# A transformer block on one core: the setup phase folded into the projection phase, every third off-diagonal step of chunks 2 and 7 summed by DMA, and another order of work in the last chunk

**Profile.** One profiled execution on the slowest core, in us unless ns is written; L12 is line 12 of the kernel. 1 busy time (PEld: TensorE's weight loads), 2 busy tenths in 40 slices (PEclk: granted clock), 3 DMA queues, 4 the chain that ended last, 5 costly groups with the idle time before them and its releaser, 6 DMA issues. The chain is left out here.

```text
span 2870.7 us, 59210 instructions
## 1 busy us (share of the span) xinstructions
PE 2757.2 (96%) x24144; PEld 1332.1 (46%) x24144; DVE 2073.0 (72%) x2198; ACT 1698.8 (59%) x2212; POOL 512.1 (18%) x423
## 2 busy tenths in 40 slices
PE   6999969999999999999999988999999999999997
PEld 3888823333333343333333333454555554555453
DVE  3777759999899989999899876755455555555543
ACT  3667669988989889988989954322222222222221
POOL 2888821221012101221112101000000000000000
PEclk8999979999999999999999999999999999999999
DMA  4344448898577776788567643110101010101000
GB/s 159 102 110 108 113 115 190 179 198 174 136 173 170 167 166 165 165 182 177 137 147 170 135 110 121 59 44 1 45 0 45 0 45 1 45 0 45 1 15 15
DMA packets 217224, 296.46 MB, mean 103 GB/s; under 512 B 96273, under 2 KB 145425, under 8 KB 215441
## 3 DMA queue, kind: packets, MB, share of 16 engines
q0 software_dynamic: 40896, 148.92, 24.5%
q1 hardware_dynamic: 176080, 143.99, 18.1%
HBM read 111.97 MB, written 42.20 MB: 54 GB/s over the span
## 5 line engine op out<-in xcount | busy, mean ns | idle before, releaser
L1029 ACT ACTIVATE squares<-pair_ps 128x1024 f32<-128x1024 f32 (+3 forms) x1152 | 1040.6, 961 | 102.0 <-PE pair_ps L905 95.6
L1216 DVE TENSOR_TENSOR powers<-squares 128x2048 f32<-128x2048 f32 x404 | 906.3, 2284 | 91.4 <-ACT squares L1029 89.3
L925 PE MATMUL pair_ps<-powers,shared 128*32 128x512 f32 (+3 forms) x4608 | 556.7, 558 | 14.5 <-ACT squares L1029 14.5
L944 PE MATMUL pair_ps<-powers,ones 128*32 128x512 f32 (+3 forms) x3552 | 419.6, 547 | 0.0
L1551 ACT ACTIVATE shared<-ring,unscale 128x512 f32<-128x512 f32 x128 | 88.0, 687 | 526.8 <-PE ring L1458 526.8
L905 PE MATMUL pair_ps<-q_stack,shared 128*32 128x512 f16 (+3 forms) x5120 | 357.9, 364 | 5.8 <-ACT squares L1029 3.3
L1472 PE MATMUL y_ps<-w_down,kept 128*128 128x512 f16 x1536 | 340.6, 382 | 10.6 <-DVE kept L1668 10.6
L1628 DVE SCALAR_TENSOR_TENSOR hid<-ring,unscale,shared 128x512 f32<-128x512 f32 x128 | 95.9, 749 | 299.0 <-ACT shared L1551 299.0
L1086 POOL DMA_DIRECT2D power_sum<-powers x216 | 186.6, 921 | 682.1 <-DVE powers L1216 364.0
L905 PEld LDWEIGHTS pair_ps<-q_stack,shared 128*32 128x32 f16 x5120 | 138.9, 97 | 336.6 <-issue 257.5
L905 PE MATMUL pair_ps<-first_q,shared 128*32 128x512 f16 (+3 forms) x4096 | 281.6, 362 | 9.5 <-DVE ones L1099 7.6
(11 more groups left out here) (176 smaller groups left out, 3386.5 us busy)
## 6 DMA issues: line engine op xcount, KB each, us to landing
power_sum<-powers POOLq DMA_DIRECT2D x264, 512.0 KB, 5.8
shared<-qk_scr SPq DMA_DIRECT2D x128, 128.0 KB, 5.2
x_in<-in_x SPq DMA_DIRECT2D x32, 256.0 KB, 2.9
v_scr<-v_out SPq DMA_DIRECT2D x32, 256.0 KB, 2.6
qk_scr<-qk_round SPq DMA_DIRECT2D x32, 256.0 KB, 2.4
qk_scr<-qk_rest SPq DMA_DIRECT2D x32, 256.0 KB, 2.4
first_q<-qk_scr SPq DMA_DIRECT2D x64, 128.0 KB, 3.6
shared<-v_scr SPq DMA_DIRECT2D x32, 256.0 KB, 5.9
```

The costliest lines, as they stand in the source:

```text
L925: mm = pe.matmul(sums_ps(j)[hh * D:(hh + 1) * D, 0, n0:], v_grp[:, i, hh * D:(hh + 1) * D], both(powers, st, POWBUF)[:, hh, n0:], start=(i ...
L944: mm = pe.matmul(sums_ps(j)[hh * D:(hh + 1) * D, 1, n0:], ones[:, :], both(powers, st, POWBUF)[:, hh, n0:], start=(i == 0), stop=(st == ch ...
L1029: act.activation(half(squares, u, SQBUF)[:, :, n0:], score_ps(u)[:, :, n0:], ACT.Square).then_inc(squares_ready, 1)
L1216: dve.tensor_tensor(pw[:, :, :], sq[:, :, :], sq[:, :, :], ALU.mult).then_inc(dve_powers, 1)
```

**Timings so far.**

| what | value |
|---|---|
| time, median of 3 (lowest to highest) | 2870.01 us (2869.87 to 2873.05) |
| the profiled execution: its time / its span | 2872.48 us / 2870.7 us |
| TensorE matmul (PE) busy | 2757.2 us, 96% of the span |
| TensorE weight load (PEld) busy | 1332.1 us, 46% |
| VectorE (DVE) busy | 2073.0 us, 72% |
| ScalarE (ACT) busy | 1698.8 us, 59% |
| GpSimd (POOL) busy | 512.1 us, 18% |
| share of the chain that ended last: PE | 36% |
| the projection, attention and MLP phases begin | at 41 us, at 390 us, between 1690 and 1740 us |

**Task.**

```python
mod = (silu(c) @ wmod).reshape(1, 6, 1, 512)            # c: 1 x 512, wmod: 512 x 3072
sa, ca, ga, sb, cb, gb = (mod[:, n] for n in range(6))
ga, gb = (sign(g) * maximum(abs(g), 0.25) for g in (ga, gb))
h = layernorm(x) * (1 + ca) + sa                         # x: 1 x 4096 x 512
q, k, v = split(h @ w_qkv)                               # w_qkv: 512 x 1536
q, k = (layernorm(rope(t)) * ln_scale + ln_bias for t in (q, k))    # in each head
a = tril(einsum('bhnd,bhmd->bhnm', q, k) ** 4)
att = einsum('bhnm,bhmd->bhnd', a / a.sum(-1), v)
x = x + ga * (att @ w_out)
h = layernorm(x) * (1 + cb) + sb
hid = silu(h @ w_gate) * (h @ w_up)
x = x + gb * (keep_2_of_4(hid) @ w_down)
```

**Patch.** It does four things.

- There is no setup phase any more. The first two modulation rows (for the first layer norm) and the split of w_qkv are done ahead of the first tiles inside the projection phase; w_qkv is loaded and split in three column parts of 1 MB. The other four rows are loaded in steps 2 to 5 of the projection and multiplied by TensorE in its last steps; the gates are clamped by VectorE during the first group of the attention.
- At the end of the projection, the keys and queries of the first two chunks are loaded in four separate steps (before: those of the first chunk, all in one step), and three operations of the last tile go from GpSimd to VectorE.
- In the attention every chunk from 2 on has every third off-diagonal step summed by DMA. Before, chunks 2 and 7 had every fourth.
- In the last MLP chunk TensorE runs the down projection of slice 2 after the last gate and up matmuls, the kept values of slice 3 have a buffer of their own, and the output is stored in four parts.

```diff
@@ projection_phase, before the steps named
+            # sync engine
+                if s == FIRST:
+                    sp.dma_start(c_col[:, :], ...).then_inc(c_loaded, 16)
+                    sp.dma_start(x_in[0][:, :], x_v[0]).then_inc(x_loaded[0], 16)
+                    for n in range(2):
+                        sp.dma_start(mod_early[n][:, :, :], wmod_v[n]).then_inc(early_loaded[n], 16)
+                    sp.dma_start(raw[0][:, :, :], wqkv_v[0]).then_inc(raw_loaded[0], 16)
+                    sp.dma_start(x_in[1][:, :], x_v[1]).then_inc(x_loaded[1], 16)
+                    for c in range(1, 3):
+                        sp.dma_start(raw[c][:, :, :], wqkv_v[c]).then_inc(raw_loaded[c], 16)
...
+                if 2 <= s < 6:
+                    sp.wait_ge(w_split, 3)
+                    sp.dma_start(mod_late[s - 2][:, :, :], wmod_v[LATE[s - 2]]).then_inc(late_loaded, 16)
+                if s == NB - 6:
+                    sp.dma_start(keep["w_out"][:, :]..., ins["w_out"]...).then_inc(w_out_loaded, 16)
+                for c in range(2):
+                    if s == NB - 5 + 2 * c:
+                        load_ahead(c, first_k[c], E, K_PARTS)
+                    if s == NB - 4 + 2 * c:
+                        load_ahead(c, first_q[c], 0, Q_PARTS)
-                if isinstance(s, int) and s == NB - 1:
-                    load_ahead()
+            # tensor engine
+                if s == -1:
+                    pe.wait_ge(silu_done, 2)
+                    for n in range(2):
+                        pe.wait_ge(early_loaded[n], 16)
+                        mod_row(early_ps[:, n, :], mod_early[n]).then_inc(mod_summed, 1)
+                    pe.wait_ge(ident_ready, 2)
+                if s == NB + 1:
+                    pe.wait_ge(parts_ready, NB - 1)
+                    pe.wait_ge(late_loaded, 4 * 16)
+                    for n in range(2):
+                        mod_row(gate_ps[:, n, :], mod_late[n]).then_inc(gates_summed, 1)
+                if s == NB + 2:
+                    pe.wait_ge(hT_ready, NB)
+                    mod_row(late_ps[0], mod_late[2]).then_inc(late_summed, 1)
...
+            steps(pe, step, before)
+            pe.wait_ge(v_ready, NB)
+            mod_row(late_ps[1], mod_late[3]).then_inc(late_summed, 1)
+            # vector engine
+                if s == -1:
+                    dve.wait_ge(ident_ready, 2)
+                    for n in range(2):
+                        dve.wait_ge(mod_summed, n + 1)
+                        pick(n, early_ps[:, n, :], float(n))
+                    split_w(0)
+                if s == 0:
+                    split_w(1)
+                    split_w(2)
...
+                    if final(t):
+                        dve.tensor_tensor(rot[:, :, :], rot_cos[:, :, :], rot_sin[:, :, :], ALU.add).then_inc(rot_ready, 1)
...
+                    if final(t):
+                        dve.tensor_tensor(cent[odd][:, :, :], rot[:, :, :],
+                                          hmean[:, :].unsqueeze(2).broadcast_to([P, QKH, D]), ALU.subtract).then_inc(cent_ready, 1)
...
+            dve.tensor_tensor(qk_rest[(NB - 1) % 2]..., qkT[:, :], qk_round[(NB - 1) % 2]..., ALU.subtract).then_inc(rest_ready, 1)
+            # scalar engine
+                if s == -1:
+                    round_w(0)
+                    act.wait_ge(cols_ready, 2 * KT)
+                if s == 0:
+                    round_w(1)
+                    round_w(2)
@@ attention_phase
         by_dma = [st for st in range(S) if st not in diagonals and
-                  (steps[st][1] % 3 == 1 if 3 <= steps[st][0] < NCH - 1 else steps[st][0] >= 2 and steps[st][1] % 4 == 2)]
+                  steps[st][0] >= 2 and steps[st][1] % 3 == 1]
...
+                    if is_first(g) and (st - CLAMP_AT) % 2 == 0 and 0 <= st - CLAMP_AT < 16:
+                        clamp((st - CLAMP_AT) // 8, (st - CLAMP_AT) // 2 % 4)
@@ mlp_phase
+        def kept_in(c, i):
+            return hT[NCH % 2] if last(c) and i == IC - 1 else kept
...
-            sp.dma_start(out_v[NCH - 1], x_mid[(NCH - 1) % 2][:, :, :]).then_inc(out_stored[(NCH - 1) % 2], 16)
+            for b in range(BPC):
+                sp.wait_ge(out_ready, (NCH - 1) * BPC + b + 1)
+                sp.dma_start(out_v[NCH - 1][:, b, :], x_mid[par][:, b, :]).then_inc(out_stored[par], 16)
...
-                    if i > 0:
+                    if i > 0 and not (last(c) and i == IC - 1):
                         down(c, i - 1)
...
             chunks(pe, chunk)
+            down(NCH - 1, IC - 2)
             down(NCH - 1, IC - 1)
```

More of the change, by code:

```diff
@@ L70, in spare @@
     return keep["shared"][:, 10 * STACK + n * CHUNK:10 * STACK + (n + 1) * CHUNK]
[L73 to L203, removed]
-            dve.wait_ge(bound_step, 4)
-            dve.reciprocal(qk_unit[:, :], qk_power[:, :]).then_inc(bound_step, 1)
-            dve.wait_ge(bound_step, 5)
-            dve.tensor_scalar(keep["qk_scale"][:, :], keep["qk_scale"][:, :], qk_unit[:, :], QK_TOP, ALU.mult, ALU.mult)
-            dve.tensor_scalar(keep["qk_bias"][:, :], keep["qk_bias"][:, :], qk_unit[:, :], QK_TOP, ALU.mult, ALU.mult)
@@ L248, in projection_phase @@
         v_out = [sb(f"v_out{i}", [P, E]) for i in range(2)]
+        c_col = sb("c_col", [P, KT])
+        silu_c = sb("silu_c", [P, KT])
+        silu_wide = sb("silu_wide", [P, KT, P])
+        picked = sb("picked", [P, 2 * KT, P])
+        ln_rows = sb("ln_rows", [P, 2, D])
+        ln_max = sb("ln_max", [P, 2])
+        qk_bound = sb("qk_bound", [P, 1])
+        qk_power = sb("qk_power", [P, 1])
+        qk_unit = sb("qk_unit", [P, 1])
+        mod_early = [mod_rows(keep, n) for n in range(2)]
+        raw = [mod_rows(keep, 2 + c) for c in range(3)]
+        mod_late = [mod_rows(keep, 2 + n) for n in range(4)]
+        LATE = (2, 5, 3, 4)
         xT_ps = pb("xT_ps", [P, KT, P])
@@ L253, in projection_phase @@
         qkT_ps = pb("qkT_ps", [P, QK])
+        early_ps = qkT_ps[:, :].rearrange("p (n e) -> p n e", n=2)
+        gate_ps = qk_ps[0][:, :, :].rearrange("p (n h) d -> p n (h d)", n=2)
+        late_ps = (xT_ps[:, :, :].rearrange("p k n -> p (k n)"), v_ps[:, :])
+        c_loaded = sem("c_loaded")
+        early_loaded = [sem(f"early_loaded{n}") for n in range(2)]
+        raw_loaded = [sem(f"raw_loaded{c}") for c in range(3)]
+        late_loaded = sem("late_loaded")
+        ln_loaded = sem("ln_loaded")
+        ident_ready = sem("ident_ready")
+        eps_ready = sem("eps_ready")
+        silu_done = sem("silu_done")
+        mod_summed = sem("mod_summed")
+        cols_ready = sem("cols_ready")
+        w_rounded = sem("w_rounded")
+        w_split = sem("w_split")
+        bound_step = sem("bound_step")
+        gates_summed = sem("gates_summed")
+        late_summed = sem("late_summed")
         x_loaded = [sem(f"x_loaded{i}") for i in range(2)]
@@ L288, in projection_phase @@
         v_stored = [sem(f"v_stored{i}") for i in range(2)]
+        wmod_v = ins["wmod"].rearrange("(k p) (s n) -> s p k n", p=P, s=6)
+        wqkv_v = ins["w_qkv"].rearrange("(k p) (c n) -> c p k n", p=P, c=3)
         x_v = ins["x"].rearrange("o (t p) e -> (o t) p e", p=P)
@@ L293, in projection_phase, with final, steps @@
         qk_dst = qk_scr.rearrange("a (c p) n -> a p c n", p=P)
-        FIRST, PEELED, TAIL, LAST = -2, 6, NB - 4, NB + 2
+        FIRST, PEELED, TAIL, LAST = -2, 6, NB - 6, NB + 2
         def live(t):
             return not isinstance(t, int) or 0 <= t < NB
-        def steps(eng, step):
+        def final(t):
+            return isinstance(t, int) and t == NB - 1
+        def steps(eng, step, before):
             for s in range(FIRST, PEELED):
+                before(s)
                 step(s, s % 2)
@@ L326, in _, with load_ahead @@
         def _(sp):
-            def load_ahead():
-                sp.dma_start(keep["w_out"][:, :].rearrange("p (k e) -> p k e", k=KT),
-                             ins["w_out"].rearrange("(k p) e -> p k e", p=P)).then_inc(w_out_loaded, 16)
+            def load_ahead(c, stack, row, parts):
                 for par in range(2):
-                    sp.wait_ge(round_stored[par], BPC // 2 * 16)
-                    sp.wait_ge(rest_stored[par], BPC // 2 * 16)
-                for stack, row, parts in ((first_k, E, K_PARTS), (first_q, 0, Q_PARTS)):
-                    for a, part in enumerate(parts):
-                        src = qk_scr[part, row:row + P, 0:CHUNK].rearrange("(h d) n -> d h n", h=HPG)
-                        sp.dma_start(stack[a * D:(a + 1) * D, :, :], src).then_inc(first_loaded, 16)
+                    sp.wait_ge(round_stored[par], (c + 1) * BPC // 2 * 16)
+                    sp.wait_ge(rest_stored[par], (c + 1) * BPC // 2 * 16)
+                for a, part in enumerate(parts):
+                    src = qk_scr[part, row:row + P, c * CHUNK:(c + 1) * CHUNK].rearrange("(h d) n -> d h n", h=HPG)
+                    sp.dma_start(stack[a * D:(a + 1) * D, :, :], src).then_inc(first_loaded, 16)
```

(130 more changed lines are left out.)

42 lines of the change are left out of this document (36 added, 6 removed).

**Effect.** Faster: a run takes 0.98% less time than it did.

The changed kernel takes 2844.25 us (median of 4 runs, 2836.45 to 2845.62), the kernel before 2870.09 us (4 runs, 2869.87 to 2873.05). The ratio is 0.9902, with a 95% interval of 0.9883 to 0.9921. The gain is 26 us, where 61 had been forecast.

The account below looks back on a forecast made before the run. The prediction took TensorE, busy 96% of the span, to set the pace; gains of 27 (start), 10 (hand-over), 10 (sums) and 14 us (end) sum to 61 us, giving 2809 us, range 2797 to 2825.

Parts of the forecast that it names:

- the sums: Attention: 12 added steps summed by DMA, three in each of 4 groups, lose their denominator matmuls; 10 us gained.
- The step that failed: Attention sums: transfers of 5.8 us each, three steps apart, fit as in chunks 3 to 6, leaving TensorE the limit.
- The worth of a sum: Attention: denominator matmuls take 419.6 us over 444 steps, 0.95 us a step, for 12 added steps; 10 us.
- Start: Before the projection: first matmul at about 22 us instead of 52.20, 3 us lost again during splitting; 27 us gained.
- Hand-over: Projection to attention: 7.63 us rope-table wait goes, shorter last-tile operations give some 3, late rows mostly fit idle time; 10 us.
- End: Last MLP chunk: moved down projection fills TensorE's 10.56 us idle time, 12 us, plus 2 for the smaller last store.
- one way to a slower kernel: Attention: TensorE waits out 5.8 us for each of 12 added sums, 70 us lost against 51 gained, 2889 us; slower 0.02.

**Why the prediction was wrong.**

The forecast was 2809 us (2797 to 2825), from four gains: 27 us at the start, 10 at the hand-over to the attention, 10 from the sums by DMA, and 14 at the end. The measured time is 2844.25 us. Faster was right; the size was not, because one of the four gains, the sums, was a loss: the attention took 23.9 us longer.

- **Main cause.** In chunk 7 every third step instead of every fourth was summed by DMA, and that cost 24.6 us: with the old choice of steps put back in chunk 7 alone, the changed kernel took 2819.62 us. In the three groups that have a successor, the next group's keys and values are loaded during chunk 7. Beside these loads a 512 KB transfer of the sums landed 8.7 us after its issue (median in one such chunk), and 5.4 us without them. Each transfer adds to the result of the one before, so the chain runs one transfer at a time for each half, and a sum was due every 7.0 us. The backlog filled the 8 steps of buffered powers; VectorE then waited for a free slot, ScalarE and TensorE for VectorE, and at the end of the group TensorE for the last landing. Chunk 7 of these groups grew from 74.6 us to between 76.6 and 82.0, and the chunk after it from 8.6 us to between 11.5 and 12.4. In a kernel that leaves the loads out and keeps the sums, chunk 7 took 72.9 us and the whole 2814.69 us; without the loads and with the old choice of steps it took 2820.28 us, so the loads alone cost nothing that shows. The kernel before, given the new choice of steps and nothing else, went from 2871.06 to 2890.68 us.
- **The step that failed** is "The transfers, 5.8 us each, come three steps apart and fit as they do in chunks 3 to 6." The 5.8 us is a median over the whole run. In the kernel before, it was 5.6 us in chunk 6 of group 1 (905.6 to 967.2 us), where three steps take 6.6. In chunk 7 of that group (967 to 1041 us), beside the loads, it was already 8.0 us, above the 7.0 us that three steps take there and below the 9.3 us of four:

```profile
power_sum<-powers POOLq DMA_DIRECT2D x14, 512.0 KB, 8.0
shared<-qk_scr SPq DMA_DIRECT2D x24, 128.0 KB, 5.4
```

- **The worth of a sum** (0.95 us of denominator matmuls for each of 12 steps, put at 10 us in all) came out nearly as forecast where the chain kept up. Chunk 7 has two more such steps, which makes 1.9 us a group; without the loads it went from 74.6 to 72.9 us, so 1.7 us, and TensorE was busy for 71.80 of 73 us. Over the whole kernel without the loads, every third step in chunk 7 was 5.6 us faster than every fourth, against 7.6 for its 8 steps. For the other 4 steps, one in each chunk 2 (3.8 us by the forecast), the runs leave 0.6 to 3.6 us.
- **Start: right in sum, in part by luck.** The forecast, reckoned from the loads, had the first projection matmul at about 22 us instead of 52.20 and 3 us lost again while the weights were split: 27 us gained. It starts at 23.82 us, and the projection after it takes no longer (308.4 us after 309.1): 29.0 us. What set the 23.82 us was work on the engines: ScalarE rounds the first part of w_qkv from 13.28 us on, so that load had landed, and TensorE's last wait, 5.36 us, was for the normalised rows of the second tile.
- **Hand-over: right in kind, 7.0 us against 10.** The wait of 7.63 us for the rope table is gone; VectorE now idles 0.20 us before the same product. The 3 us expected from the operations of the last tile that were moved from GpSimd to VectorE did not come: from that product to the first matmul of the attention it took 24.26 us before and 24.59 after. Two of the three moved operations became shorter (2.92 to 1.23 us and 2.12 to 1.22), but the first took 2.31 us on VectorE after 2.35 on GpSimd, and a later VectorE operation that was not moved took 3.15 us instead of 1.22, both beside an operation of GpSimd that was already running. How much the four late rows cost here was not measured apart.
- **End: right.** TensorE's idle time of 10.56 us before the last down projection is 0.20 us now, its matmuls take 10.53 us instead of 12.80, and the smaller last store ends sooner: 14.8 us against 14.
- The forecast named one way to a slower kernel: TensorE waits out the 5.8 us of each of the 12 added sums, 70 us in all. Waits for the added sums did come, in chunk 7 and through VectorE's buffers, and cost 24.6 us. They were given too little weight because the transfers were judged by their median over the run.

The three parts apart from the attention gained 50.8 us. With the old choice of steps back in chunk 7 the attention took 1334.5 us (1335.3 in the kernel before, counted alike), and the kernel was 51.9 us faster than the kernel before, which took 2871.53 us beside it: the three gains are all there, and what the change lost, it lost in chunk 7.

**What to carry to other kernels.**

A chain of transfers that each wait for the one before moves one transfer per latency. That latency has to be compared with the interval at which work falls due in the stage where the chain runs. The latency has to be read in that stage and beside the loads that share it; a median over the run hides it. Here a chain with 1.6 us to spare per link (7.7 us for what fell due every 9.3) cost nothing that shows, and one with 1.7 us too little (8.7 for 7.0) fell behind at every link and then stopped the engines through the buffers that it held.

**What the runs showed of the hardware that was not expected.**

Sums issued by GpSimd and loads issued by SyncE slow each other down when both are in flight: a 512 KB sum took 5.4 us without the loads and 8.7 us beside them, while the 128 KB loads of keys took a median of 8.4 us in that same chunk and 6.0 us with a sum only every fourth step. The Trainium skill, page "DMA: Bandwidth & Descriptors", section "SWDGE vs HWDGE vs iDMA", says that transfers issued by GpSimd and by SyncE feed different queues of the same DMA engines, which take turns between them. These latencies agree with that; no run shows the turns themselves.

The moved operations of the last tile showed the other thing. The timeline of the changed kernel, GpSimd and VectorE:

```profile
331.03 2.15 POOL L607 TENSOR_TENSOR qk_rest<-qkT,qk_round 128x1024 f16<-128x1024 f32 x1
...
331.94 2.31 DVE L427 TENSOR_TENSOR rot<-rot_cos,rot_sin 128x1024 f32<-128x1024 f32 x1
...
336.83 1.23 DVE L458 TENSOR_TENSOR cent<-rot,hmean 128x1024 f32<-128x1024 f32 x1
336.91 3.14 POOL L607 TENSOR_TENSOR qk_rest<-qkT,qk_round 128x1024 f16<-128x1024 f32 x1 [3.73 <-ACT qk_round L559]
...
337.98 3.15 DVE L468 TENSOR_TENSOR qkn<-cent,hrstd 128x1024 f32<-128x1024 f32 x1
```

The VectorE operations of 2.31 and 3.15 us read two tensors in SBUF and end 1.07 and 1.08 us after the GpSimd operation that was already running (333.18 to 334.25, and 340.05 to 341.13), about the 1.2 us that such an operation takes alone: each did next to nothing until GpSimd had ended. It went the other way round, too: the GpSimd operation that started at 336.91, just after a VectorE operation of 1.23 us that also reads two tensors there, took 3.14 us instead of 2.15. The Trainium skill, page "SBUF — State Buffer", section "SBUF: two separate sides", says that VectorE, when it has two inputs in SBUF, and GpSimd, when it reads SBUF, share a pair of ports which the one that starts first keeps for its whole instruction. These rows agree. So moving an operation from GpSimd to VectorE saved time here only where no other operation of GpSimd was running when it started, and it could hold up one that started after it.
